# Expert phases that make gate and up already turned, from weights copied to a fixed place, and Newton steps on VectorE for the third front's roots

### What does this kernel compute?

```python
x = x + 0.5 * ffn(layernorm(x))
x = x + attn_and_moe(layernorm(x))
x = x + 0.5 * ffn(layernorm(x))

def ffn(x):                      # 16 experts, 2 for each token, hidden 128
    logits = x @ router_w.T
    top_vals, top_idx = top_k(logits, 2)
    gates = sigmoid(top_vals)
    gate, up = split(x @ gate_up_w[e], 2)      # 128 -> 2 x 128
    h = silu(gate) * up
    out_e = h @ down_w[e]
    moe = sum over the two experts of gates * out_e
    shared = (silu(x @ sg.T) * (x @ su.T)) @ sd.T
    return moe + shared
```

### What was edited?

The expert phases make gate and up with the weights as the stationary operand and the turned rows as the moving one, so the result comes out turned, [hidden, tokens]; the turning of the hidden rows and its copy are gone, and with them one turn of the loop. The weights of each tile are first copied by VectorE from their place in the table of all experts to one of two fixed buffers. The turned rows get two PSUM banks. In the third front the roots move from GpSimd to VectorE: a guess from the bits and three Newton steps.

```diff
+def inverse_root(nc, link, out, value, bits, scratch):
+    link(nc.vector.tensor_single_scalar(bits, value.bitcast(I32), 1, ALU.arith_shift_right))
+    link(nc.vector.tensor_scalar(out.bitcast(I32), bits, -1.0, float(ROOT_GUESS), ALU.mult, ALU.add))
+    for _ in range(3):
+        link(nc.vector.tensor_tensor(scratch, value, out, ALU.mult))
+        link(nc.vector.scalar_tensor_tensor(scratch, scratch, -0.5, out, ALU.mult, ALU.mult))
+        link(nc.vector.scalar_tensor_tensor(out, scratch, 1.5, out, ALU.add, ALU.mult))
...
 # both expert phases, TensorE
-            for i in range(PAIRS + 3):
+            for i in range(PAIRS + 2):
                 if i < PAIRS:
-                    if i >= 1:
-                        pe.wait_ge(turn_copied, i)
+                    if i >= 2:
+                        pe.wait_ge(turn_copied, i - 1)
...
                     pe.wait_ge(turn_copied, q + 1)
+                    pe.wait_ge(fixed_ready, q + 1)
                     for h in range(width(q)):
-                        last = nc.tensor.matmul(gu_ps[q % 2][:, h, :], rows_t[q % 2][:, h * P:(h + 1) * P],
-                                                core.gate_up[:, expert[2 * q + h], :], start=True, stop=True)
+                        for g in range(2):
+                            last = nc.tensor.matmul(gu_ps[q % 2][:, g, h * P:(h + 1) * P],
+                                                    fixed[q % 2][:, h, g * FFN_HID:(g + 1) * FFN_HID],
+                                                    rows_t[q % 2][:, h * P:(h + 1) * P], start=True, stop=True)
                     last.then_inc(gu_done, 1)
...
-                    for h in range(width(q)):
-                        last = nc.tensor.transpose(ht_ps[q % 2][:, h * P:(h + 1) * P], hid[q % 2][:, h, :], core.c("ident"))
-                    last.then_inc(hid_turned, 1)
...
 # both expert phases, VectorE
+            def fix_weights(i):
+                mine = [vec.value_load(core.expert_ids[0:1, 2 * i + h:2 * i + h + 1], min_val=0, max_val=FFN_EXPERTS - 1)
+                        for h in range(width(i))]
+                if i >= 2:
+                    vec.wait_ge(gu_done, i - 1)
+                for h in range(width(i)):
+                    last = nc.vector.tensor_copy(fixed[i % 2][:, h, :], core.gate_up[:, mine[h], :])
+                last.then_inc(fixed_ready, 1)
...
-                    nc.vector.tensor_tensor(hid[q % 2][:, 0:width(q), :], gate[q % 2][:, 0:width(q), :],
-                                            gu_ps[q % 2][:, 0:width(q), FFN_HID:], ALU.mult).then_inc(hid_ready, 1)
-                q = i - 2
-                if 0 <= q < PAIRS:
-                    vec.wait_ge(hid_turned, q + 1)
-                    if q >= 2:
-                        vec.wait_ge(out_done, q - 1)
-                    nc.vector.tensor_copy(hid_t[q % 2][:, 0:width(q) * P], ht_ps[q % 2][:, 0:width(q) * P]).then_inc(hid_copied, 1)
+                        vec.wait_ge(out_done, q - 1)
+                    nc.vector.tensor_tensor(hid_t[q % 2][:, 0:width(q) * P], gate[q % 2][:, 0:width(q) * P],
+                                            gu_ps[q % 2][:, 1, 0:width(q) * P], ALU.mult).then_inc(hid_ready, 1)
+                if i + 1 < PAIRS:
+                    fix_weights(i + 1)
...
 # the third front, GpSimd
-            scale(0)
-            scale(1)
             for j in range(S):
                 pool.wait_ge(slots_ready, j + 1)
                 scatter(j, 0)
-                if j + 2 < S:
-                    scale(j + 2)
                 pool.wait_ge(copied, j + 1)
                 scatter(j, 1)
 # the third front, VectorE
+                link(nc.vector.tensor_scalar(var_eps[:], mean_var[j % 2][:, :, 1], LN_EPS, None, ALU.add))
                 if j >= 2:
-                    vec.wait_ge(scale_ready, j - 1)
-                nc.vector.tensor_scalar(neg_mean[j % 2][:], mean_var[j % 2][:, :, 0], -1.0, None, ALU.mult)
-                nc.vector.tensor_scalar(var_eps[j % 2][:], mean_var[j % 2][:, :, 1], LN_EPS, None, ALU.add).then_inc(stats_ready, 1)
+                    vec.wait_ge(norm_ready, j - 1)
+                inverse_root(nc, link, rstd[j % 2][:], var_eps[:], root_bits[:], root_scratch[:])
+                nc.vector.scalar_tensor_tensor(offset[j % 2][:], mean_var[j % 2][:, :, 0], -1.0, rstd[j % 2][:], ALU.mult, ALU.mult
+                                               ).then_inc(scale_ready, 1)
+                vec.wait_ge(scale_ready, j + 1)
```

More of the change, by code:

```diff
@@ L88 @@
 FAR = float(2 ** 20)
+ROOT_GUESS = 0x5F375A00
 def constants():
@@ L765, in ffn_experts @@
         rows_t = [s.sb(f"rows_t{k}", [P, 2 * P]) for k in range(2)]
-        gate = [s.sb(f"gate{k}", [P, 2, FFN_HID]) for k in range(2)]
-        hid = [s.sb(f"hid{k}", [P, 2, FFN_HID]) for k in range(2)]
-        hid_t = [s.sb(f"hid_t{k}", [P, 2 * P]) for k in range(2)]
+        gate = [s.sb(f"gate{k}", [FFN_HID, 2 * P]) for k in range(2)]
+        hid_t = [s.sb(f"hid_t{k}", [FFN_HID, 2 * P]) for k in range(2)]
+        fixed = [s.sb(f"fixed{k}", [P, 2, 2 * FFN_HID]) for k in range(2)]
+        fixed_ready = s.sem("fixed_ready")
         out = [s.sb(f"out{k}", [P, 2, D]) for k in range(2)]
-        t_ps, down_ps = s.ps("t_ps"), s.ps("down_ps")
-        gu_ps = [s.ps(f"gu_ps{k}", [P, 2, 2 * FFN_HID]) for k in range(2)]
-        ht_ps = [s.ps(f"ht_ps{k}") for k in range(2)]
+        t_ps, down_ps = [s.ps(f"t_ps{k}") for k in range(2)], s.ps("down_ps")
+        gu_ps = [s.ps(f"gu_ps{k}", [FFN_HID, 2, 2 * P]) for k in range(2)]
         out_ps = [s.ps(f"out_ps{k}") for k in range(2)]
@@ L777, in ffn_experts @@
             s.sem(n) for n in ("turned", "turn_copied", "gu_done", "silu_done", "hid_ready"))
-        hid_turned, hid_copied, out_done, out_copied = (
-            s.sem(n) for n in ("hid_turned", "hid_copied", "out_done", "out_copied"))
+        out_done, out_copied = (s.sem(n) for n in ("out_done", "out_copied"))
         shared_ready, shared_done, x_updated = s.sem("shared_ready"), s.sem("shared_done"), s.sem("x_updated")
-        units = SharedUnits(s, *shared, banks=(ht_ps, out_ps)) if shared else None
+        units = SharedUnits(s, *shared, banks=((s.ps("unit_ps"), down_ps), out_ps)) if shared else None
         stores = core.ffn_out_rows.rearrange("(a p) d -> p a d", p=P)
@@ L802, in _ @@
             pe.wait_ge(core.experts_loaded, 16 * 2)
-            for i in range(PAIRS + 3):
+            for i in range(PAIRS + 2):
                 if i < PAIRS:
                     pe.wait_ge(arrived[i % ring], 32 * (i // ring) + 16 * width(i))
-                    if i >= 1:
-                        pe.wait_ge(turn_copied, i)
+                    if i >= 2:
+                        pe.wait_ge(turn_copied, i - 1)
                     for h in range(width(i)):
-                        last = nc.tensor.transpose(t_ps[:, h * P:(h + 1) * P], rows[i % ring][:, h, :], core.c("ident"))
+                        last = nc.tensor.transpose(t_ps[i % 2][:, h * P:(h + 1) * P], rows[i % ring][:, h, :], core.c("ident"))
                     last.then_inc(turned, 1)
@@ L829, in _ @@
                         pe.wait_ge(units.kept, UNITS - RANK_UNITS)
-                    for h in range(width(q)):
-                        last = nc.tensor.transpose(ht_ps[q % 2][:, h * P:(h + 1) * P], hid[q % 2][:, h, :], core.c("ident"))
-                    last.then_inc(hid_turned, 1)
-                q = i - 3
-                if 0 <= q < PAIRS:
-                    pe.wait_ge(hid_copied, q + 1)
                     if q >= 2:
@@ L860, in _ @@
                         act.wait_ge(gu_done, i - 1)
-                    nc.scalar.activation(rows_t[i % 2][:, 0:width(i) * P], t_ps[:, 0:width(i) * P], ACT.Copy).then_inc(turn_copied, 1)
+                    nc.scalar.activation(rows_t[i % 2][:, 0:width(i) * P], t_ps[i % 2][:, 0:width(i) * P], ACT.Copy).then_inc(turn_copied, 1)
                 q = i - 1
@@ L867, in _ @@
                         act.wait_ge(hid_ready, q - 1)
-                    nc.scalar.activation(gate[q % 2][:, 0:width(q), :], gu_ps[q % 2][:, 0:width(q), 0:FFN_HID], ACT.Silu).then_inc(silu_done, 1)
-                q = i - 3
+                    nc.scalar.activation(gate[q % 2][:, 0:width(q) * P], gu_ps[q % 2][:, 0, 0:width(q) * P], ACT.Silu).then_inc(silu_done, 1)
+                q = i - 2
                 if 0 <= q < PAIRS:
@@ L879, in _ @@
         def _(vec):
+            def fix_weights(i):
[6 more added lines that the diff above has]
+                last.then_inc(fixed_ready, 1)
+            vec.wait_ge(core.experts_loaded, 16 * 2)
+            fix_weights(0)
             for i in range(PAIRS + 2):
@@ L884, in _ @@
                     if q >= 2:
-                        vec.wait_ge(hid_turned, q - 1)
-                    nc.vector.tensor_tensor(hid[q % 2][:, 0:width(q), :], gate[q % 2][:, 0:width(q), :],
-                                            gu_ps[q % 2][:, 0:width(q), FFN_HID:], ALU.mult).then_inc(hid_ready, 1)
-                q = i - 2
```

(26 more changed lines are left out.)

### What does the profiler show before the change?

The page is one execution under the profiler, slowest core; times in us unless marked ns, Lnnn a source line. Parts: engine busy times, 40 slices in busy tenths (PEclk is TensorE's granted clock), DMA queues, the critical chain, the costliest instruction groups (busy, mean ns, idle before and its releaser), DMA issues. The chain is left out here.

```text
span 752.1 us, 10790 instructions
## 1 busy us (share of the span) xinstructions
PE 530.7 (71%) x2860; PEld 400.9 (53%) x2860; DVE 385.7 (51%) x1192; ACT 284.4 (38%) x713; POOL 416.2 (55%) x444
## 2 busy tenths in 40 slices
PE   3889899995237989986149998715776559999800
PEld 3834778873125777865138776513322247888600
DVE  5874444442255999745812121158775225555417
ACT  4745343342234557634022442222535314444400
POOL 4413777762787684101067777516777707777730
PEclk9999999997556899965559999955678859999955
DMA  8260355552111121134011111063111323333238
GB/s 218 73 185 22 102 140 155 157 160 60 42 45 41 33 66 29 45 110 136 5 39 49 54 49 54 36 171 91 46 47 46 106 48 102 104 103 108 78 114 246
DMA packets 88519, 66.12 MB, mean 88 GB/s; under 512 B 10151, under 2 KB 80940, under 8 KB 88461
## 3 DMA queue, kind: packets, MB, share of 16 engines
q1 hardware_dynamic: 75596, 40.85, 19.3%
q0 software_dynamic: 11712, 24.04, 11.1%
q10 hardware_dynamic: 1152, 0.53, 0.3%
HBM read 36.63 MB, written 28.75 MB: 87 GB/s over the span
## 5 line engine op out<-in xcount | busy, mean ns | idle before, releaser
L1893 POOL DMA_INDIRECT ffn_pairs<-ffn_out,ffn_target x79 | 77.4, 979 | 44.6 <-issue 22.0
L792 POOL DMA_INDIRECT ffn_rows<-norm_rows,core_gather_id x79 | 76.9, 974 | 39.5 <-issue 20.7
L299 POOL DMA_INDIRECT attn_back<-ffn_out_rows,core_back_slot x64 | 63.5, 992 | 33.1 <-issue 18.4
L1646 POOL DMA_INDIRECT expert_rows<-front_norm,front_slot_int x64 | 62.3, 974 | 24.4 <-issue 18.4
L1536 ACT ACTIVATE moe_hid<-moe_hid_ps,core_b 128x320 f32<-128x320 f32 x64 | 33.5, 527 | 54.1 <-PE moe_hid_ps L1509 53.5
L1465 POOL DMA_INDIRECT moe_rows<-moe_rows,core_gather_id x40 | 39.1, 977 | 24.9 <-SPq L1442 13.0
L1921 PE MATMUL ffn_gu_ps<-core_gate_up,ffn_rows_t 128*128 x158 | 45.5, 412 | 7.9 <-issue 6.0
L887 DVE TENSOR_TENSOR ffn_hid<-ffn_gate,ffn_gu_ps 128x256 f32<-128x256 f32 (+1 forms) x40 | 16.7, 418 | 66.7 <-ACT ffn_gate L868 65.8
L821 PE MATMUL ffn_gu_ps<-core_gate_up,ffn_rows_t 128*128 x158 | 45.0, 408 | 7.9 <-issue 6.3
L1475 POOL DMA_INDIRECT moe_pairs<-moe_out,core_scatter_id x40 | 39.0, 975 | 19.1 <-issue 11.3
L1521 PE MATMUL moe_out_ps<-core_moe_w,moe_hid 128*128 128x128 f32 x320 | 47.8, 294 | 0.0
(11 more groups left out here) (275 smaller groups left out, 1359.4 us busy)
## 6 DMA issues: line engine op xcount, KB each, us to landing
ffn_rows<-expert_rows SPq DMA_DIRECT2D x79, 64.5 KB, 1.9
ffn_out_rows<-ffn_out SPq DMA_DIRECT2D x39, 128.0 KB
core_moe_w<-in_w SPq DMA_DIRECT2D x8, 512.0 KB
moe_pairs<-core_zero SPq DMA_DIRECT2D x4, 1024.0 KB, 5.7
front_pair<-moe_pairs SPq DMA_DIRECT2D x8, 512.0 KB, 4.9
last_pair<-ffn_pairs SPq DMA_DIRECT2D x8, 512.0 KB, 5.9
core_x<-in_x SPq DMA_DIRECT2D x8, 256.0 KB, 4.6
norm_rows<-front_norm SPq DMA_DIRECT2D x8, 256.0 KB, 2.2
```

The lines of the kernel that those rows point to most:

```text
L299: pool.indirect_dma_start(out=self.got[j % self.depth][:, k, b, :], out_offset=None, in_=self.rows, in_offset=bass.IndirectOffsetOnAxis(ap ...
L792: pool.indirect_dma_start(out=rows[i % ring][:, h, :], out_offset=None, in_=core.norm_rows, in_offset=bass.IndirectOffsetOnAxis(ap=core.ga ...
L1646: pool.indirect_dma_start(out=core.expert_rows, out_offset=bass.IndirectOffsetOnAxis(ap=slot_int[:, j, g:g + 1], axis=0), in_=norm[j % rin ...
L1893: pool.indirect_dma_start(out=core.ffn_pairs, out_offset=bass.IndirectOffsetOnAxis(ap=target[:, n:n + 1], axis=0), in_=out[q % deep][:, h, ...
```

### What were the times without the change?

| what | value |
|---|---|
| median of 3 runs | 752.76 us (748.91 to 752.88) |
| the profiled execution | 753.91 us, span 752.1 us |
| PE busy | 530.7 us, 71% |
| PE weight loads busy | 400.9 us, 53% |
| DVE (VectorE) busy | 385.7 us, 51% |
| ACT (ScalarE) busy | 284.4 us, 38% |
| POOL (GpSimd) busy | 416.2 us, 55% |
| mean granted TensorE clock | 0.831 |

### What did the forecast say?

GpSimd's indirect transfers were taken to pace both expert phases, and VectorE to become the third front's pacer. Terms -4 - 1.5 + 3 + 2.5 = 0 gave 752 us, 8 in 10 between 743 and 764 us.

### Did it help?

Run time went up by 1.7%.

The changed kernel takes 764.74 us (median of 10 runs, 759.44 to 771.41) against 751.3 us before (10 runs, 748.91 to 754.62): ratio 1.017, 95% interval 1.0142 to 1.0199, so 13.4 us slower. The ratio leaves out the run at 771.41 us, which is over 1.5% above the fastest; the medians keep it. The profiled execution has a span of 764.4 us against 752.1 us.

What follows compares the result with a forecast made beforehand.

Steps and rivals of the forecast that it cites:

- Inside the expert phases the change gains and costs nothing, since GpSimd's transfers set the pace: Both expert phases: 79 indirect transfers at 1.26 us, about 99.5 us, stay; less TensorE work and VectorE's weight copies change nothing.
- VectorE paces the front at 11.6 us a step, the same as GpSimd's period before: Third front: with the roots, VectorE's step without waits is 11.6 us, equal to GpSimd's earlier period, so VectorE becomes pacer.
- Two roots ahead of the first slots delay them by 2 us, and the last slots come 2.5 us later: Third front: first slots 2 us later, last about 2.5 us later than 584.9 us; table, blank rows and next phase follow.
- One pipeline step fewer brings the first scatter forward by 1.5 us: Start of the last expert phase: first scatter no longer waits for turned hidden rows and their copy, about 1.5 us less.
- The end of the first phase comes 4 us earlier against its last gather: End of the first expert phase: less work for a pair and one pipeline step fewer take about 4 us off.
- 3 us are lost to hindrance: Both expert phases: VectorE's weight copies in SBUF and GpSimd's indirect transfers may hinder each other, estimated at 3 us.
- The strongest way to slower: Weight copies stretch each of 158 transfers by 0.08 us, VectorE's front step is 12.4 us: 13 + 8 - 5.5, about 768 us.

### Why was the prediction wrong?

The forecast was no change: 752 us, 743 to 764 us likely, as a sum of gains of 4 and 1.5 us at the ends of the expert phases, 3 us lost to VectorE and GpSimd hindering each other, and 2.5 us lost in the third front. The kernel became 13.4 us slower, 764.74 against 751.3 us. The main cause is that the change puts new serial work on VectorE, whose turn then sets the pace in both places. In the third front the three Newton steps made the front 8.6 us longer (122.5 against 113.9 us); the Newton roots alone made the kernel 7.6 us slower, and with one step in place of three the changed kernel took 755.98 us and the front 113.7 us. In the last expert phase the expert numbers that VectorE loads into registers ahead of its weight copies made it the slowest engine, and the scatters took 7.2 us longer from first to last (108.5 against 101.3 us); with those loads taken out of that phase and the copies kept, the changed kernel took 756.4 us and its scatters 101.8 us. With the first scatter 1.4 us nearer to the start of the last phase, the two places come to 14.4 us in the profiles, against 13.4 us measured.

- *Inside the expert phases the change gains and costs nothing, since GpSimd's transfers set the pace.* Wrong, and one of the two steps that failed most: a term put at nothing that measured 7.2 us in the last phase. The forecast named the two copies and left out what finds their address: two register loads at 0.52 us, which put 1.2 to 1.3 us of idle VectorE ahead of each pair of copies. For 4 pairs of the last phase VectorE has 4 times about 0.33 us of hidden product, 0.33 us of targets, 1.25 us of gap and 0.5 us of copies, and 1.9 us of shared work: about 11.5 us, an estimate from the starts in its timeline, against 11.45 us measured and some 10.1 us that GpSimd needs for 8 scatters. Without the loads VectorE waits 36.8 us for gates again. The phase that gathers lacks the two target operations, 1.3 us less for 4 pairs; there VectorE and GpSimd are about level, and no such loss shows: the gathers took 102.0 us from first to last, and 101.7 us with the old expert code beside the new front.
- *VectorE paces the front at 11.6 us a step, the same as GpSimd's period before.* The pace is right, 11.62 us measured; that nothing is lost by it is wrong, and the other of these two steps. GpSimd's period before was 11.6 us, but the slots came faster than that: VectorE's first two steps behind the first slots took 9.2 and 9.1 us, and all seven 10.55 us on average. They became 11.45 us on average, 6.3 us over the seven.
- *Two roots ahead of the first slots delay them by 2 us, and the last slots come 2.5 us later.* The first slots came 1.5 us later, counted from the start of the front, but the last ones 7.8 us (97.7 us in against 89.9), and the front ended 8.6 us later. The forecast reckoned VectorE's steps without their waits. One wait stayed: TensorE turns the last rows only after the places of the step before and a unit of the shared expert, so the logits came 5.12 us after VectorE was free, and VectorE's last turn took 10.4 us instead of its own 5.2 us. Without that wait the last slots would have come 2.7 us later than before, close to the forecast, as an estimate from these two traces. In the trace of before the wait at that place (5.87 us) stood behind GpSimd's root; with the root gone from GpSimd, TensorE's order of work took its place.
- *One pipeline step fewer brings the first scatter forward by 1.5 us.* Right: from the first turning of rows in the last phase to the first scatter it is 10.0 us (615.6 to 625.60) against 11.5 us (608.7 to 620.17).
- *The end of the first phase comes 4 us earlier against its last gather.* Wrong. From the start of the last gather to the start of the attention it is 15.0 us against 15.4, and 16.0 us with only the expert phases changed against 16.1 us with only the roots changed. TensorE still turned the last rows at 173.71 us and the last eviction waited 2.59 us for its output buffer (1.00 us before).
- *3 us are lost to hindrance.* Near in size, not shown to come from the copies. GpSimd's transfers were busy 79.2 and 80.0 us against 76.9 and 77.4 us, 4.9 us more, but the first phase was busy 78.9 us with the old code beside the new front too. Most of it stands elsewhere: the transfers that overlapped one of VectorE's 15 long products of the shared expert took 7.6 us more than the same number of usual ones, against 3.8 us before, and in the first phase the old expert code beside the new front lost 4.1 us that way, the changed code 4.3 us. Nor was the ground for the forecast the rule, a small copy of 0.36 us beside a transfer against 0.20 us alone: in the front before, the same copy ran beside a transfer in 0.19 and 0.20 us too (at 533.23 and 554.04 us).

The strongest way to slower that the prediction named, about 768 us, came near the measured time, in part by luck: it took a VectorE step of 12.4 us in the front and transfers stretched by the copies. VectorE did pace the front, but at 11.6 us a step, and in the last phase GpSimd waited for VectorE's targets while the transfers beside copies hardly changed.

### What carries over to other kernels?

An operation whose address comes from a register costs more than its row: count the register loads on the engine that runs it, in its sequencer's rows and not in its busy time, and sum a whole turn of that engine's loop before calling the engine free. Work moved off a pacing engine helps only if the engine that gets it has more slack in the same stage than the work takes; here VectorE was 51% busy over the kernel, but its own 9.1 us were most of a front step of 10.6 us, and twelve small dependent operations added about 2.4 us (561.27 to 563.69 us in one step). Read the pace of a stage over all of its steps: the 11.6 us of GpSimd held for GpSimd, and the early slots came every 9.1 to 9.2 us. A wait at one place may have two causes one behind the other: before counting it as gone, follow what the awaited engine does in its program order.

### What did the runs show of the hardware?

- The Newton operations on 128 x 4 elements, each waiting for the one before, took 0.16 us and started 0.20 us apart.
- A load of one expert number from SBUF into a register of VectorE took 0.303 us in the median, and 0.52 us with its arithmetic and check. The Trainium skill's page "DMA: Bandwidth & Descriptors", section "Latency and other measured facts", gives `tensor_load` a floor of about 600 ns. The load measured here is shorter, and the measurement decides.
- An indirect transfer of GpSimd that starts while VectorE runs its 128 x 1024 product of two SBUF operands ends 0.81 to 0.85 us after that product, however early in it it began; only one that begins as the product ends takes its usual time (0.94 us in two cases of the changed kernel). In the changed kernel, rows of VectorE and of GpSimd in the first phase:

```profile
111.06 1.21 DVE L917 TENSOR_TENSOR phase_shared_gates<-phase_shared_gates,core_moe_w 128x1024 f32<-128x1024 f32 x1
```

```profile
111.14 1.95 POOL L805 DMA_INDIRECT ffn_rows<-norm_rows,core_gather_id  x1 [0.30 <-issue]
```

  The product ended at 112.27 us and the transfer at 113.09 us; in the last phase it was 659.13 and 659.98 us. One that had started just ahead of a product (101.03 us, product at 101.19 us) took 1.06 us. So the cost of such a product, nothing to 1.1 us, hangs on the moment, and moves with any change of timing. The Trainium skill's page "SBUF — State Buffer", section "SBUF: two separate sides", describes a pair of ports that VectorE and GpSimd share, of which a VectorE operation with two SBUF inputs and a GpSimd operation that reads SBUF keep each other out, whoever starts first. The trace agrees for a transfer that starts inside the product; the other way round it shows no delay, as all 16 products took 1.21 or 1.22 us, also where a transfer had begun first. The weight copies stretched a transfer of the last phase by little: those that overlapped a copy and no product took 0.974 us on average, 1.09 us at most, and those that overlapped neither 0.967 us.
